# The order table of a fused FFN, attention, FFN kernel: output work of the last batch held for its last tile, and single parts moved by a few places

## The diff under test

Only the table ORDER differs. In every word dense parts move between S, P and M of a chunk and to neighbouring chunks, and statistics, normalizations, E and Y move by a few places. The first word gives its "b" parts to the start of the second, still ahead of the first S. Counted up to the same S, the table before and after are apart in this way (parts issued, after less before):

| S number | a | b | c |
|---|---|---|---|
| 48 | 0 | 0 | 1 |
| 120 | 0 | 26 | -20 |
| 144 | 4 | 0 | 0 |
| 264 | 0 | 22 | -20 |
| 432 | 4 | -1 | -3 |
| 456 | 5 | 1 | -7 |
| 480 | 0 | 0 | -16 |
| 504 | 0 | 1 | -27 |
| 528 | 0 | 0 | -52 |
| 552 | 0 | 0 | -37 |

In the last batch the four words of attention hold 10, 46, 77 and 75 "c" before and 14, 29, 60 and 108 after; the last word 52 and 53. In the word of the last tile (S numbers 516 to 575) the "c" stand in the first 22 of 60 chunks before, and in nearly all of them after. Its words and the last one:

```diff
-    "SPMccSPEMccyccSIcPMcccSPMccccSYPMccccSPMccccSPMcccSPMcccSPM3cccSPMycccSPMc3ccSPMcycccSPMc3cccSPMcyccSPMc"
-    "cSPMc3cccSPEMcccycSIcPMcccSPMccccSYPMccccSPMccccSPMcSPMSPMSPMSPMSPMSPMSPMSPMSPEMSIPMSPMSYPMSPMSPMSPMSPMS"
-    "PMSPMSPMSPMSPMSPMSPMSPEMSIPMSPMSYPMSPMSPMSPMSPMSPMSPMSPMSPMSPMSPMPM",
-    "PEIYcccccccccccc333ycycycccccc3cccyccccccccccccccccccccccccccccc",
+    "SPcMSPEMcSIPMcccSPcMccSYPccMcSPM3SyccPM3SPMccScPcMScPMScPc3yMScPcMScPMSPccMcSPMcSyPcMccSccPEMcSIPccM3SP"
+    "yccMSYcPcMcSPMccSPMScPcMcScccPMScccPMScPcMcSPMcSPcccMSPMccSPMSPcMcS3ccPEMSIPMSccyPMSY3PccMSPMcyccSPMScPM"
+    "ScPc3cMSPMScPMSPcccMySPcMSPMcSPcMSPcMSPcc3cEMSIccPMSPMycSYPcMSPMcScPMSPccMcSPcMcSPccMScPccMSPMcScPMSPccM"
+    "SPMcPM",
+    "PEIYccccc3cccccycccc3ccccycccccc3ccccyccccc3ccccycccccccccccccccc",
```

More of the change, by code:

```diff
@@ L150 @@
-    "cSPMc3cccSPEMcccycSIcPMcccSPMccccSYPMccccSPMccccSPMcSPMSPMSPMSPMSPMSPMSPMSPMSPMSPEMSIPMSPMSYPMSPMSPMSPMS"
-    "PMSPMSPMSPMSPMSPMSPMSPMSPEMSIPMSPMSYPMSPMSPMSPMSPMSPMSPMSPMSPMSPMSPMPM",
-    "PEIYcccccccccccc333ycycycccccc3cccyccccccccccccccccccccccccccccc",
+    "bbb",
+    "bbbbbbbbbb1bbbbbbbbb1bbbbbbbbbbbbbbbbbbbbbbbbb1bbbb1bbbbbbbbSaaaaaaSaaMaaaaSPaa2MaSab2bbbaxPMSaaaPEMaSxa"
+    "aaaaIP2MSaaaaPMSYPEaaxMaSIaPMS2PMxaSaYPEMSIbb1bbbbbbbPbbbMbbbbb",
+    "b1bbbbbbbbbbbbbbbbbbbbbbbbbbbbb1bb1bbbbbbSPMaaaaaaSYPaa2EaaMaSaIaaaPMSPaaaa2MSabYbPMSxbPbaxM1SPaMaaaaSP2"
@@ new lines @@
+    "aMaaaSPEcxaaaMa2aSIPcMccScPcMccSYPcMSPMcSPMccScPMccSPxccEMccScIaPaMa33SPaaMbbybbSbYbbbPMSPbbMSyPMb1bbbbS"
+    "bbPMbbSPEbMbbbbSIPMbbbbSbPMbbSYPbbbbMSPaaaMaSb2bbbaaaabPbbb1b1bbbbbbbbbMb",
+    "bS1PMaaaaaSPEMaaacScIccPMSPcc1xcbMSYPM2bbba3SPaaaaaMS2PaaacMSxPccccMSxPMaaaayaSPaMccSPcMSP2McccSPcEcccMS"
+    "xIP3cMccaSPcccMcSbyYbbbPMSPMbbbbSbPb1MSPbbbbaM1aSPaaMbbSPbMbaaSPMaabSPbbb2bMbSPbbbEMbaSIPaaMacSxPcccMcSb"
+    "YPMbbSPbbbbMSPM1ccccSPbbMbbSPaMaaaSbPMbcSPcMcSPcbbMbSbb2bbbPEMSaaaaIPMbxSPMcccScbbYbP3MSPbcccMSPcccMbSPb"
@@ new lines @@
+    "Mbb3bSPayaaaMSaPaaMS2PaMa",
+    "ScPaMycScaPaEaxMaSIPccc2cMScPacMSYxPcccaMSPccbM3bSPbbMccy1SPaaaMaS3PMaaaaScccc2PMSPbbbMbSPbcMySPbMaaa1aS"
+    "PcccMcSbbPMSPbMbbbSPEbbcxMccSIPcaMaaSacPM2bbSYPbbbbcMS1PcccMbSPbb1MbcSPcMcxcaSaaabPMS1bPccMcScPbbbMSPbbc"
+    "MSPcbMbSPbMbcSPMcbSPcMcbSPEbbbbM3cScIbbb3PMbSbPcMcbSYPMbbbbSPMbbbbSPMayaaaa2SPMaaaaSPcMccaySxPcMcccSPaaa"
+    "3Ma2SPccccMScaPcxMScPMacSPMcbSPMbbbbSPbybEbMcScIcPca3MSaaaaPMySaaYacPMSccc1cPMSPaa2aaMS1PMccccSPMa1aaa2S"
+    "ccxxcPMSPMccaaSaPaM1cSccccPMSPMcccSPbbM",
@@ new lines @@
+    "SPMbbbbbSPEMbbbbSIPbMbbSbbbPMbbSYPEMbSIbPMbSccPMcSYPEccMcbSIPMccSccbbPMSYPEMbbbbbbSIPbbb3bbbbbbbbbbbbM",
+    "bSP3MbbbbaSYPaaayEaMcccSIPccMc3c2aSPMaaaaSYxPaaayaMaSyPcMc2cccSPcMcSPMcxccSPcEccMcScI3PcccccMScyccPccM1S"
+    "cYcccPMS1cPMcaSPaaMaaSPbbbMbSbPbEMbbbSIPbbbbbMSPMbbbbbSYPbbbbMbSPbbMbbSbPMSccccPMSbPbbEbbMSIPbMaaaSPabM2"
+    "bSYPbbxMcSPcaMaaaccbSPMbbbbbb3bbbbbybbbb",
+    "SPaMaa1accSP2aEaaaMcSIPccccMSPMccccSYPccbMbSP3bb3aMSyPMaaaaSPcxMa2aaaSPcMcccxSPMaaaaSPMacSPMcccSPccEyMcc"
+    "SIaPcMccSPM2ccxccSYPccMaSPaaM3aaySPbMb1bbSPbMbbbSbPMb1SPbMbbbbbbSPMbbSPMbb1bbSPEMbaaaaSIPMc2bbbSPMbaaaSa"
@@ new lines @@
+    "YbPcMScccbPMSbPMbbbSP1MbbbbxSPbMcccSPMcaaaSPMabSPbbbbMSPEbccccMSIPbbb2bMSPbMccaSYPaMaacxSPcMccbS3PbbbMcS"
+    "PccMc3bSPbbbMbSPMaaaaSyPMa",
+    "aSaPM2aaSPccEMcaxySIPaaaaMS2PccMccScYPacMxSPcccaMS3PcMcbybSPbbMcSPcMaaaSPaaa3aMSabbbPyMSP2bMcccScPcMbSPM"
+    "bxc1cccSPbMbS1PMbbaaSPaEa1bbMbSIPbcccMScbPM1aaSYaPaMbSPcbMbbSPbc2ccMcSPbbbMxbSPccccMSPMaaaaSbbPMcSPccMcb"
+    "SPbM1bbbSPMbbbbSPcMScccPMSbccbPEMSbbbIbPMSPMccbbb3SYPbMccSPbbMbbbb3SPbMbbbaSyPaaaaM2SPaMaaaSPMccca3SPccc"
+    "McSyPxaaaMa2ScPMccSPcMcaSPMccSPMcxccSPccEMcaSIPbbb3MybSPbbbMb1SYPaaaaMySPaaaMaSPc1cccM2SPcMaaaSPaMcccScP"
@@ new lines @@
+    "caMSaaaPMSPxc2c1MccSPccccMxSPaaaMaSPMc",
+    "cSccbPMbSPEbMbbbbbSIbPMbSPMbbSYPEcccccMcSccIPMSccbbPMSYPEMbbbbbbSIbPMSbbPbbMSYPEbbbbbMbSIPbbb3bb3bbbbbbb"
+    "bbbMb",
+    "SPbb1bbaMSyYPaaaEacccM2SIPcMccc3aSPaaMaaSYxyPaaaaMaSP2cMcycccSPcMcSPMcxccS1cPEcMccSIPcM3cccccySccPcMSYPc"
+    "cMcccSPccMcaSPaMa1aaSPbbbMbSPEbbMbbbSIPMbbbbSPbbbbbbMSYPbbbbMSPMbbbbbSPMbSccccPMSbbPbEbMSIbbaaPMSaabbPMS"
+    "YP2bbMcSPMcaaaxabbSPMccb3bbbbbbbybbbbb",
+    "b1SPaaMaaccSPaE2aMaacSIPcccMcSPc3ccMcSY3PccbbMSbbPaMSyPaaaacMSPaaxMaa2SPccccMSPMxaaaaSPMacScPMccSPyaccEc"
@@ new lines @@
+    "MSccIP2cMcSPccxccMScYcPaM1SPM3aaaaSPMbbbbSPbbbbMSPMbbS1PbbMybbbbbSPMb1bSPbbbMbSPEbaMaaaSIPMc2bbbSPMbaaaS"
+    "YabPMcScccPMbSbPMbbbSPM1bbbxbSPMbcccSPcMaaaSPMabSPbMbbbSPbccEcMcSbb2bbIPMSbPcMcaSaYPaaMcxSPc3MccbSPbMbbc"
+    "SPMcccbSPbbM3bbSPMayaaaSPM",
+    "aSa2aaaPMScPEMayccSIaaaaPMS2PcMxcccScYPacMSxPcMcca3SPMccbbSPbbMycSPca3MaaSPMaaaaySPabbMbSP2bcMccScPcbMSx"
+    "PMbccccSPbMbS1PbMbaaSPaabEbMSbbIccPMSccbPMaSYPaM1aa1bSPcbbMbb1SPc2ccMcSPbbMbbSPcc1MccSPMaaaaSbPbcMScccxP"
+    "bMSPbbMbbSPbMbbbScPMScccPMSbPbccEMSbbIbb3PMSPccbMbbSYPMbccSPMbbbbbSPb3bMbbbaSPayMaaaSPa2MaaaSPMcccaSyPxc"
@@ new lines @@
+    "McccSPaa3MaaScc2cPMSPMccaSPMccSPcMccSPccxEcaMSyIPbbbMbSb3bbbPMSaaaYaPMSPyaaaaMSPcM2cccxSPcaaMaSP1aMcccSc"
+    "PMc1aSP1aaaMcScP2MccSPccMcxcSPaMaaaSPM",
+    "bcScccbPMSbbPEMbbbSbbbIPMSbbPMSYPcccccEMcScIcPMSccbbPMSYPbEMbbbbbSIbPMSbPMSYPbbbbEMbbbbbbSIPb3bbbbb3bbbb"
+    "Mbbb",
+    "bbSPbbbbaMSYayaa1aPEc2cMcSIPccccMaSPaM3aaaxSyYPaaaMaaSyP2cMccccSPMccScxccPMSccP3EMccSIP1Mccc1cccSPccMaSY"
+    "PaaaabMSyPbMbbbSbbPMSbPbMbSPEbMbbbbSbbbbIPMSPbMbbbbSYPbbbMbaSPMaaaSbPMbSPMbbbb2SPEMbbbbbSIPMaaaabSPbbbMb"
@@ new lines @@
+    "bxaaaaSYPaMaaaSPbMbbbS2bPMb",
+    "bbbbSPcMccccxcScPccEbMSbbbIaPMSPaaaaMaSaYPMaa2SaccPMSPccMaaSaxacPMS2PccMcSxaPMccScPMScccPMSaP3EMSbIybbPb"
+    "MSPMbbbSYPbM3bSbPbMbSbPMbbSPbybbMSPbMcSPbbbbMbSPMccSccPcM3cSPEMbbbbSIcPbMbSbPbbbbMSYPcycccMSPbbbbMSccPMb"
+    "SbPcc3MSPbbMbbSPcMccSPcbMSbbPMbSbbbPEbMSIbcyPMcScccPMSbYbPbbMSbPcMcScPMScPccMScPMcScPMccScPM",
+    "SPcMSPEMcSIPMcccSPcMccSYPccMcSPM3SyccPM3SPMccScPcMScPMcScPc3yMScPcMScPMSPccMcSPMcSyPcMccSccPEMcSIPccM3SP"
+    "yccMSYcPcMcSPMccSPMScPcMcScccPMScccPMScPcMcSPMcSPcccMSPMccSPMSPcMcS3ccPEMSIPMSccyPMSY3PccMSPMcyccSPMScPM"
@@ L153 @@
+    "ScPc3cMSPMScPMSPcccMySPcMSPMcSPcMSPcMSPcc3cEMSIccPMSPMycSYPcMSPMcScPMSPccMcSPcMcSPccMScPccMSPMcScPMSccPM"
+    "SPMcPM",
+    "PEIYccccc3cccccycccc3ccccycccccc3ccccyccccc3ccccycccccccccccccccc",
 )
```

## What the kernel has to compute

```python
# x: (32, 2048, 1024) float32; 16 heads of 64, projected to a latent of 32
x = x + 0.5 * ffn(layernorm(x))                  # ffn(h) = h @ weight.T + pooled(h) @ disha: one 1024x1024 matrix
q, k, v = split(layernorm(x) @ c_attn_w.T + b)
q_lat, k_lat, v_lat = q @ q2l_w.T, k @ kv2l_w.T, v @ kv2l_w.T          # + biases
q_lat, k_lat = rope(q_lat), rope(k_lat)
att = softmax(causal((q_lat @ wqk_w.T + b) @ k_lat.T * 32 ** -0.5))
x = x + (att @ v_lat @ l2o_w.T + b).reshape(B, T, C) @ cproj_w.T + b
x = x + 0.5 * ffn(layernorm(x))
```

## The kernel as it stood

| letter | piece |
|---|---|
| S, P, M | scores (and exponential), values, mask of the next chunk of attention |
| E, I, Y | end of a head group: sums and values out of PSUM, inverse, product |
| a | next part of the first FFN and its transposes, tiles 1 to 15 |
| b | next part of the heads: Q, K, V, rotation, norms |
| c | next part of the outputs: projection CP, transposes T3, second FFN F2 |
| 1, 2, 3 | statistics of the three layer norms (DVE, then GpSimd) |
| x, y | normalized rows for T2 and for T3 (DVE) |

### Profiler output for the unedited kernel

The page is one execution under the profiler, slowest core; times in us unless marked ns, Lnnn a source line. Parts: engine busy times, 40 slices in busy tenths (PEclk is TensorE's granted clock), DMA queues, the critical chain, the costliest instruction groups (busy, mean ns, idle before and its releaser), DMA issues.

```text
span 1884.9 us, 36219 instructions; the slowest of 8 cores (1864.2 to 1884.9 us)
## 1 busy us (share of the span) xinstructions
PE 1638.7 (87%) x13310; PEld 615.1 (33%) x13538; DVE 1160.1 (62%) x1978; ACT 1259.6 (67%) x873; POOL 346.5 (18%) x614
## 2 busy tenths in 40 slices
PE   4777889999988998999998999999989999998556
PEld 1333333333333333333333333333333333333113
DVE  5665767666557676666557666676657766555004
ACT  2252757777766766777766766777767767777771
POOL 3322121211212121211212121211212221200000
PEclk9898999999999999999999999999999999999558
DMA  9972305233051423314051423214151411112001
GB/s 233 224 175 58 98 27 130 96 77 114 29 157 40 135 74 90 113 54 143 29 146 52 135 73 91 102 53 143 41 146 51 113 51 68 57 68 101 1 1 45
DMA packets 65021, 171.21 MB, mean 91 GB/s; under 512 B 5969, under 2 KB 26705, under 8 KB 64850
## 3 DMA queue, kind: packets, MB, share of 16 engines
q1 hardware_dynamic: 43346, 143.72, 22.0%
q0 software_dynamic: 21504, 25.17, 9.4%
HBM read 126.92 MB, written 67.11 MB: 103 GB/s over the span
## 4 chain that ended last, share of the span: by engine, by line
PE 68%; ACT 11%; DVE 7%; DMA 6%; issue 5%; POOL 1%; SPq 0%; DVEq 0%; ACTq 0%; POOLq 0%
PE PS L623 11%; PE PS L601 11%; ACT PT L1091 10%; PE PS L682 10%; PE PS L700 9%; PE PS L725 7%; PE PS L658 5%; DMA xT_sb<-xT 5%; PE PS L673 5%; PE PS L731 5%; PE PS L613 2%; PE PS L671 1%; DVE bn L869 1%; DVE w_sb L928 1%; DMA x_sb<-ffnT 1%
## 5 line engine op out<-in xcount | busy, mean ns | idle before, releaser
L1091 ACT ACTIVATE PT<-PS,bexp 128x2048 bf16<-128x2048 f32 (+1 forms) x576 | 1078.5, 1872 | 397.0 <-PE PS L700 381.3
L700 PE MATMUL PS<-q_sb,k_sb 32*128 32x512 bf16 (+3 forms) x2560 | 229.7, 364 | 94.2 <-ACT PT L1091 91.0
L601 PE MATMUL PS<-me_w,xT_sb 128*128 128x512 bf16 x974 | 253.2, 391 | 33.6 <-DMA xT_sb<-xT 16.8
L623 PE MATMUL PS<-lnT,wqk_w 128*128 128x512 bf16 x969 | 245.5, 386 | 12.1 <-issue 4.6
L682 PE MATMUL PS<-me_w,lnT 128*128 128x512 bf16 x965 | 241.1, 380 | 13.0 <-issue 4.8
L869 DVE BATCH_NORM_STATS2 bn<-x_sb 128x6 f32<-128x512 f32 x384 | 245.7, 682 | 5.5
L725 PE MATMUL PS<-PT,v_sb 128*32 128x512 bf16 (+3 forms) x2560 | 232.9, 371 | 4.7 <-ACT v_sb L843 2.6
L731 PE MATMUL PS<-PT,consts_sb 128*32 128x512 bf16 (+3 forms) x2560 | 228.4, 364 | 0.0
L525 POOL TENSOR_SCALAR vv<-mv 128x1 f32<-128x1 f32 x192 | 39.6, 206 | 891.6 <-DVE mv L872 888.9
L928 DVE SCALAR_TENSOR_TENSOR u_sb<-PS,bqk,cos_sb 128x512 bf16<-128x512 f32 x128 | 96.0, 750 | 139.1 <-PE PS L623 139.1
L897 DVE SCALAR_TENSOR_TENSOR x_sb<-PS,rs,x_sb 128x512 f32<-128x512 f32 x128 | 95.8, 749 | 123.6 <-PE PS L601 121.8
(11 more groups left out here) (106 smaller groups left out, 1427.9 us busy)
## 6 DMA issues: line engine op xcount, KB each, us to landing
x_sb<-x SPq DMA_DIRECT2D x64, 512.0 KB, 4.7
x_d<-x_sb SPq DMA_DIRECT2D x64, 512.0 KB, 3.2
x_sb<-x_d SPq DMA_DIRECT2D x64, 512.0 KB, 4.8
out<-x_sb SPq DMA_DIRECT2D x64, 512.0 KB, 3.0
xT_sb<-xT POOLq DMA_DIRECT2D x32, 512.0 KB, 13.8
x_sb<-ffnT SPq DMA_DIRECT2D x8, 512.0 KB, 17.3
cos_sb<-cos SPq DMA_DIRECT2D x16, 128.0 KB, 2.1
sin_sb<-sin SPq DMA_DIRECT2D x16, 128.0 KB, 2.3
```

Of the source, the lines that this page charges most:

```text
L601: mm = pe.matmul(bank(bk), xT3[:, d, 128 * j:128 * j + 128], me_w[:, 1024 * d + 512 * h:1024 * d + 512 * h + 512], start=(d == 0), stop=(d ...
L623: mm = pe.matmul(bank(bk), wqk_w[:, 1024 * d + 128 * m:1024 * d + 128 * m + 128], lnT2_3[:, d, :], start=(d == 0), stop=(d == 7))
L700: mm = pe.matmul(PS[:, 512 * r + lo:512 * r + lo + 512 - q], k_sb[32 * r:32 * r + 32, 2048 * kt + T * g + 128 * (j % 4): 2048 * kt + T * g ...
L1091: act.activation(PT4[:, e % 3, :, off:], PS3[:, 0:4, off:], AF.Exp, bias=bexp[:, b:b + 1]).then_inc(*K.up("act_done", ("exp", n, i)))
```

## Timing with the edit

New time over old: 0.9641, so faster.

The changed kernel takes 1815.95 us (median of 4 runs, 1814.47 to 1817.19), the kernel before 1883.32 us beside it; the ratio is 0.9641, interval 0.9625 to 0.9658. That is 67 us less, where 18.5 us had been forecast. A number of us behind a ratio is that share of 1883.3 us.

The account below looks back on a forecast made before the run. TensorE was taken to bound the kernel before the last tile, with idle places at half clock within it. Savings of 11 + 1.5 + 5 + 1 = 18.5 us gave 1864 us, range 1848 to 1877 (8 chances in 10).

Parts of the forecast that it names:

- The shifts of a few places in the earlier tiles: Earlier tiles: small moves keep TensorE's work the same, counted as nothing, with an error of some 8 us either way.
- The output work moved out of the tiles ahead of the last: Before the last tile: about 27 parts leave ahead of chunk 504, 11 us; fewer parts in chunks 504 to 537, 1 to 2 us.
- The last tile at a clock of 1.00: Last 39 chunks: added parts hold the clock at 1.00, gap before an activation falls from 0.79 to 0.66 us; 5 us.
- the half-speed stretch: Last tile from about 1740 us: TensorE granted 0.50, 2.69 us a chunk, 2.56 by counting over the whole stretch.
- The work behind the last exponential: Final projection: keeps its 52 parts in 45 us; normalizations spread among them are worth perhaps 1 us.
- The way to a slower kernel: All 576 chunks: evictions ahead of masks, score matmuls behind late banks; 0.05 us more each, 29 us, for 1893 us; slower 0.07.

## Afterwards

### Why the prediction was wrong

**The main cause.** The kernel became 67 us faster where 18.5 us were forecast, and half of the gain came from where nothing was held back for the end: TensorE waited less in the early tiles. With the changed table used up to chunk 444 (the first 13 of the 16 tiles) alone the kernel took 0.981 of its time before, 35.8 us less; with the last three tiles and the last word changed alone, 0.985, 28.6 us less. Together that is 64 of the 67 us. In the early tiles TensorE did the same work in the same busy time (796 and 797 us over tiles 5 to 12, clock 1.00 both times), and its idle time fell from 47.9 to 28.6 us. A part of this, 3.3 us on that core, was waits for one load, the transposed input of the first FFN; averaged over the eight cores these waits fell from 10.5 to 2.1 us over the span, on the slowest core of before from 16.8 to none. For the rest, two things did it. First, other parts stand in each chunk, more evenly, so that score matmuls waited 9.9 us instead of 22.2 for the exponential before them: chunks with at most two dense parts beside a full-length exponential fell from 16 to 4. (The mix of kinds of parts changed with the number, and the two were not told apart.) Second, dense parts were put between the scores of a chunk and the values that follow them on TensorE, which are those of the chunk two before. With the new parts in each chunk but all of them behind the mask, as before, the kernel took 0.9774 of its time, 42.6 us less and 25 us short of the whole change: that is what the places within the chunks are worth. With only the masks put back ahead of the evictions it took 0.9672, so most of it, 19 us, is the parts between scores and values.

**The step that failed: "The shifts of a few places in the earlier tiles keep TensorE's work the same, and I count them as nothing".** The first half is right, the second does not follow; they were worth 35.8 us. Over tiles 5 to 12 TensorE was 94% busy, and the other 6%, 48 us, was made of some 80 short waits, each decided by which piece stands next. The trace of before held them: on core 5 TensorE was idle for 89 us in tiles 1 to 13, of which 57 are left after, against 48 in the last tile and 14 in the last word, where the forecast looked for its gain. An error of 8 us either way was allowed for, a quarter of what came. The Trainium skill, "PSUM — Partial Sum Buffer", section "Engine vs sequencer instructions", says that the other engines' queues are strict FIFO and that matmuls start and complete in program order; the traces agree: in the run with scores and values put together on TensorE the mask of an exponential done at 997.26 us waited behind an unfinished eviction and ended at 1001.97, and the values stood still for 1.22 us behind it.

**The output work moved out of the tiles ahead of the last: right in size, in part by luck.** 11 us had been forecast for chunks 444 to 504, from which 27 parts leave, and 1.5 for the next 33 chunks. Measured were 12.9 (180.7 us before, 167.8 after, the same on every core) and, averaged over the cores, 1.1. But with the same parts gone and the rest behind the masks as before, chunks 444 to 504 took 171.9 us: the parts that left gave 8.8 us, and the places within the chunks, which the forecast had at nothing, the other 4.1.

**The last tile at a clock of 1.00: only partly so.** 5 us were expected in the last 39 chunks from a full clock and shorter gaps. They gave 3.9 on average over the cores, and only 1.3 on core 5; the whole last tile gave 1.4 us on core 5 and 6.4 on core 1. The clock did not hold: by stretches of core 5 after (busy times, then PEclk),

```profile
1650.00:1710.00 60.00, 47.99 (x418) 15.35 (x414) 22.00 (x37) 45.12 (x27) 1.48 (x4) 0.94 0.20 71
1710.00:1740.00 30.00, 22.16 (x165) 5.86 (x164) 7.99 (x15) 19.25 (x11) 1.48 (x4) 0.77 0.10 36
1740.00:1760.00 20.00, 13.99 (x131) 4.07 (x131) 6.77 (x12) 15.25 (x10) 0.74 (x2) 0.91 0.08 29
```

and the 37 exponentials from 1680 to 1778 us still had 27.8 us of idle time before them, against 29.2 for as many before. TensorE in turn waited 36.5 us for exponentials in the last tile, 47.4 before: there is one buffer of scores, so scores and exponential take turns in both kernels. What counts is that 33 more parts rode along in the tile at no cost. (The pace of 2.56 us a chunk that the prediction gives for the half-speed stretch "by counting" is misread: by the starts of the last 39 exponentials it is 2.76. The sum does not use it.) The Trainium skill, "TensorE: Matmul & The Clock Gate", section "What's actually happening", says that throttled is the default state and activity releases it, with 1.2 and 2.4 GHz as the two levels; the rows agree, 0.50 before with TensorE 57% busy, and 0.77 to 0.94 (a mixture of the two levels) after with 70 to 80%.

**The work behind the last exponential: mis-sized, 1 us expected from normalizations spread among the projection's parts, 10.9 us measured on core 5 and 9.8 on average.** With the new last word of the table alone the kernel took 0.994 of its time, and the stretch behind the last exponential's start fell from 48.1 to 38.8 us on core 5; the clock of 1.00 in the whole change brought it to 37.2. The mistake was to price the moved statistics by their number, which did not change, and not by what stood behind them: the first normalization, and with it the first transposes and all of the last tile's second FFN, waited behind four additions and two statistics that it did not need, and TensorE sat idle for 6.6 us in front of those transposes.

**The way to a slower kernel was a real mechanism, covered by the same table.** It was feared that evictions ahead of masks would hold up TensorE in every chunk, 29 us in all. Put back masks ahead of evictions, and the time is 0.9672 against 0.9641 of the kernel before, so the new order on VectorE costs nothing. But take the dense parts out from between scores and values, and value matmuls wait 10.8 us for masks over eight tiles and dense units 20.8 us for evictions; that kernel kept only 16 us of the 67, and was 27 us slower than the one with scores and values together and masks first.

Not settled: that dense units wait less for evictions with parts between scores and values is measured (20.8 to 23.3 us against 10.6 to 13.3 over eight tiles), but why was not isolated. The likely reading is that the values' 0.6 us of matmuls then fall between two units that use the same PSUM bank, and give VectorE that time. Why the waits for the load fell is open too. They average 2.0 to 2.7 us a core in all five kernels with the changed words in the early tiles, and 8.4 to 10.5 in the three with the old ones, so the words cause it; of the 38.8 us that tiles 1 to 13 gave on average, some 8 go with it.

### What to carry to other kernels

When one engine is over 90% busy with a fixed order of work, read the last few per cent as a list of short waits and ask of each which neighbour could cover it: evening out filler work from chunk to chunk and standing it between a producer's and a consumer's matmuls gave more here (35.8 us, the shorter waits for the load among them) than moving a whole block of work to an idle stretch (28.6 with everything else that changed at the end). Equal busy time before and after says nothing about such moves; TensorE's waits over a stretch at full clock do. Two placement changes can each be harmless and costly together, so try them crosswise: an eviction ahead of a mask cost nothing while TensorE had something between scores and values, and 27 us of the kernel's time when it had not.

### What was not expected of the hardware

Durations repeat from core to core and run to run to within a few tenths of a microsecond where the clock stays at 1.00 (tile 5 took 42.3 us before on cores 1, 5 and 6, and 42.3 us in another kernel with the same words). The largest differences between cores come in a few tiles, and go with one load. Tile 4 took 166.8, 169.0 and 172.4 us on cores 1, 5 and 6 before. On core 6 a matmul of the first FFN waited 4.6 us there for its transposed input, on core 5 2.0 us and on core 1 2.6 us; core 1, which waited longer than core 5 and was still faster, had a mean granted clock of 1.00 in the tile, cores 5 and 6 0.98. On core 6 the clock fell with the wait: 0.66 over the 10 us that hold most of it and what follows it, 1.00 before and after, and the eight matmuls right behind it took 3.57 us, where eight of the same line took 1.90 at 564.21 us. The matmul in the timeline of PE (start, duration, idle before), and the busy times of the stretch:

```profile
553.86 3.57 PE L601 MATMUL PS<-me_w,xT_sb 128*128 128x512 bf16 x8 [4.64 <-DMA xT_sb<-xT]
```

```profile
550.00:560.00 10.00, 5.98 (x25) 1.87 (x27) 0.75 (x1) 2.66 (x2) 0.00 (x0) 0.66 0.42 129
560.00:571.00 11.00, 10.84 (x94) 3.64 (x96) 7.53 (x13) 7.80 (x7) 0.74 (x2) 1.00 0.33 114
```

Over the span behind the first chunk these waits sum to 7.1, 11.1, 8.3 and 16.8 us on cores 0, 1, 5 and 6 before, and to 2.7, 2.2, 3.4 and nothing after. No run here took this load away or moved it alone. Taken off the time of tiles 1 to 13, these waits leave a spread of 11 us between the cores where there were 21 before, so how much of the rest is theirs, by the clock they cost, stays open.
